# Two tiles of an expert unit turned by one transpose

## The chip, the cores and the metric

The kernel runs on one core of one Trainium2 chip. The metric is the device time of one execution in microseconds (us), the median of three runs. The engines are TensorE (PE, with its weight loads shown apart as PEld), VectorE (DVE), ScalarE (ACT), GpSimd (POOL) and SyncE (SP), which issues DMAs here.

## The reference, cut to what matters

A two-layer transformer-like network over 16 batches of 36 image tokens and 512 text tokens, 64 channels wide. The first layer ends in a mixture of experts: each token goes to one of eight experts by its gate, up to a capacity per expert, and an expert is two products with a relu between:

```python
buf = zeros((E, C, D)).at[idx, pos_safe].set(x, mode='drop')   # E = 8, D = 64
hmid = relu(einsum('ecd,edf->ecf', buf, w1) + b1[:, None, :])  # f = 256
ybuf = einsum('ecf,efd->ecd', hmid, w2) + b2[:, None, :]
y_tok = ybuf[idx, pos_g] * (prb * kept)[:, None]
```

The change concerns how `buf` gets from rows of tokens to columns for the first of these products. All is float32, so the up product is made of a high part and a low remainder of both operands.

## The kernel before, in words

The first layer's attention and gate run batch by batch. GpSimd scatters the normalised tokens into `slots_buf` in HBM, sorted by expert. Then come the experts, in 32 units (`B_STEPS`): for each of the eight experts a unit of 3 tiles of 128 rows (units 0 to 7), then one of 2 (8 to 15), one of 4 (16 to 23) and one of 2 (24 to 31). A unit passes through these steps, and several units are under way at a time:

- `load_unit` (SP, L1098): a DMA brings the unit's rows into `xl`, 128 partitions by t tiles by 64 channels. Four `xl` buffers; the load of a unit waits for the transposes of the unit four before, and stands on SP behind the store (`store_unit`, L1103) of a unit eight before.
- `b_turn` (PE, L1411): t transposes, one a tile, put the 64 channels on partitions 0 to 63 of bank 0 or 1, tile after tile along the columns.
- `b_stack` (ACT, L1578): one activation copies the bank's 64 partitions to `bx`, rounded to the type that TensorE multiplies in one pass: the high part.
- `b_low` (DVE, L1858): one subtraction, bank minus high part, writes the remainder to partitions 64 to 127 of `bx`: the low part.
- `b_up` (PE, L1226 and L1227): for each of two halves j of the hidden width a product with the weight's high part and one with its low part, over all 128 partitions. The weight's rows are held twice, in partitions 0 to 63 and again in 64 to 127, so both parts of the tokens meet the same weights. It ends in bank 2 + j.
- `b_relu` (ACT, L1587): two activations, one for each j. The up product of the next unit waits for them, since the banks are the same.
- `b_down` (PE, L1429), `b_bias` (DVE, L1865), `b_back` (PE, L1436 and L1439), `b_copy` (DVE, L1874 to L1879): the second product, its bias, the transposes back to rows and their copy to `yo`, from where SP stores to `expert_out`.

Each engine's instructions stand in an order that `in_order` makes of due times (`B_START`, `B_STEP` and a lag for each step) and of hand-set shifts (`PE_MOVED`, `ACT_MOVED`, `DVE_MOVED`). The order is fixed when the program is built. Semaphores then hold an instruction until its operands are there, and an engine does not pass an instruction that waits. TensorE also has `fill` products with no result that is used (L1233). Late in the stage VectorE's order has the first steps of the second layer between the units' steps: `mixed` and `mixed_stats` of batch 0. The second layer's work begins on TensorE with the transposes `t4` of batch 0 (L1197), which stand behind the down product of unit 31. GpSimd gathers a batch's expert outputs (L585) when the units that the batch needs are stored.

The second layer has the same pair of steps in the form that the change brings to the experts: `stack5` (L785, L787) copies one half of the partitions, even or odd, and `low5` (L973, L976) subtracts it and writes to the other half.

Of the kernel before, what the change touches and what calls it, by code (L numbers as in the profile page):

```python
# [6 lines left out]
F32 = mybir.dt.float32  # L7
# [3 lines left out]
ALU = mybir.AluOpType  # L11
ACT = mybir.ActivationFunctionType
# [3 lines left out]
P = 128  # L16
NB, N_IMG, N_TXT, D = 16, 36, 512, 64
# [31 lines left out]
XL, YO = 4, 3  # L49
# [94 lines left out]
def early_fusion_kernel(nc, i, out):  # L144
    with ExitStack() as ctx:
# [8 lines left out]
        def sem(name):  # L154
            if name not in sems:
                sems[name] = ctx.enter_context(nc.semaphore(name))
            return sems[name]
# [3 lines left out]
        def bank(k, n=1):  # L161
            return psum[:, 512 * k:512 * (k + n)]
# [20 lines left out]
        for pack, parts in PACKS.items():  # L183
            at = 0
            for name, shape in parts.items():
                cols = math.prod(shape[1:])
# [4 lines left out]
        ident = w["ident"]  # L191
# [41 lines left out]
        def cut(start, k, shape):  # L233
            size = shape[0] * shape[1]
            return early_x[:, start + k * size:start + (k + 1) * size].rearrange("p (a c) -> p a c", a=shape[0])

        at0 = E * RIGHT
        xl = [cut(at0, k, (4, D)) for k in range(XL)]
# [3 lines left out]
        bx = [q[:, 0:512] for q in qst]  # L242
# [576 lines left out]
        def dve_second(dve, first_experts):  # L819
# [264 lines left out]
            for name, b in in_order(DVE_TWO, DVE_MOVED, units(MOE, WEIGH_LAG, "weigh") + tiles(MOE, FINISH_LAG, "finish") + expert_units(B_START, B_STEP, NU, ((0, "b_low"), (3.1, "b_bias"), (4.4, "b_copy"))) + [(B_READY, "second_ready", 0)]):  # L1084
                table[name](b)

        def left(t):
            return LEFT if t > 2 else P

# [102 lines left out]
        banks = Banks()  # L1192
# [31 lines left out]
        def two(pe, dst, parts, rhs, cols=slice(None)):  # L1224

            pe.matmul(dst, parts[0][:, cols], rhs, start=True, stop=False)  # L1226
            return pe.matmul(dst, parts[1][:, cols], rhs, start=False, stop=True)  # L1227
# [11 lines left out]
        def _(pe):  # L1239
# [7 lines left out]
            for k in range(KC):  # L1247
                if k % (KC // PATCH_LOADS) == 0:
                    pe.wait_ge(sem(f"patches_in{k // (KC // PATCH_LOADS)}"), 16)
                for h in range(2):  # L1250
                    last = pe.matmul(bank(h)[h * D:(h + 1) * D, 0:NB * N_IMG // 2], w["tok_w"][:, k, :], patches[:, k, h * NB * N_IMG // 2:(h + 1) * NB * N_IMG // 2],
                                     start=(k == 0), stop=(k == KC - 1))
# [4 lines left out]
            for h in range(2):  # L1257
                pe.wait_ge(sem("img_t"), h + 1)
                for b in range(8 * h, 8 * h + 8):
                    last = pe.transpose(bank(2 + h)[0:N_IMG, (b % 8) * D:(b % 8 + 1) * D], img_t[:, b * N_IMG:(b + 1) * N_IMG], ident[0:D, 0:D])  # L1260
# [143 lines left out]
            def b_turn(u):  # L1404
                e, c, t = B_STEPS[u]
                if u == 0:
                    pe.wait_ge(sem("low_w"), 1)
                pe.wait_ge(sem(f"xl_in{u % XL}"), 16 * (u // XL + 1))
                banks.take(pe, (u % 2,), sem("b_low"), u + 1)
                for k in range(t):  # L1410
                    last = pe.transpose(bank(u % 2)[0:D, k * P:(k + 1) * P], xl[u % XL][:, k, :], ident[:])  # L1411
                last.then_inc(sem("b_turn"), 1)

            def b_up(u):
                e, c, t = B_STEPS[u]
                n = P * t
                pe.wait_ge(sem("b_low"), u + 1)
                for j in range(J):
                    banks.take(pe, (2 + j,), sem(f"b_relu{j}"), u + 1)
                    two(pe, bank(2 + j)[:, 0:n], split["ew1"], bx[u % 2][:, 0:n], slice((e * J + j) * P, (e * J + j + 1) * P)).then_inc(sem(f"b_up{j}"), 1)  # L1420

            def b_down(u):
                e, c, t = B_STEPS[u]
                n = P * t
                banks.take(pe, (4 + u % 2,), sem("b_by"), u + 1)
                for j in range(J):
                    pe.wait_ge(sem(f"b_relu{j}"), u + 1)
                    for h, (a, z) in enumerate(((0, left(t)), (left(t), n))):
                        last = pe.matmul(bank(4 + u % 2)[h * D:(h + 1) * D, 0:z - a], w["ew2"][:, e * J + j, :], bg[u % 2][:, j, a:z], start=(j == 0), stop=(j == J - 1))  # L1429
                last.then_inc(sem("b_down"), 1)  # L1430
# [15 lines left out]
        def _(act):  # L1446
# [122 lines left out]

            def b_stack(u):  # L1570
                e, c, t = B_STEPS[u]
                n = P * t
                if u == 0:
                    act.wait_ge(sem("low_moe"), 1)
                act.wait_ge(sem("b_turn"), u + 1)
                if u >= 2:
                    act.wait_ge(sem("b_up1"), u - 1)
                act.activation(bx[u % 2][0:D, 0:n], bank(u % 2)[0:D, 0:n], ACT.Identity).then_inc(sem("b_bx"), 1)  # L1578

            def b_relu(u):  # L1580
                e, c, t = B_STEPS[u]
# [21 lines left out]
        def _(dve):  # L1603
# [249 lines left out]

            def b_low(u):
                e, c, t = B_STEPS[u]
                n = P * t
                dve.wait_ge(sem("b_bx"), u + 1)
                dve.tensor_tensor(bx[u % 2][D:P, 0:n], bank(u % 2)[0:D, 0:n], bx[u % 2][0:D, 0:n].bitcast(F32), ALU.subtract).then_inc(sem("b_low"), 1)  # L1858

            def b_bias(u):  # L1860
                e, c, t = B_STEPS[u]
                dve.wait_ge(sem("b_down"), u + 1)
                if u >= 2:
                    dve.wait_ge(sem("b_back"), u - 1)
                dve.tensor_scalar(by[u % 2][:, 0:left(t)], bank(4 + u % 2)[:, 0:left(t)], w["eb2"][:, e:e + 1], None, ALU.add).then_inc(sem("b_by"), 1)  # L1865
# [104 lines left out]
```

## Time and profile before

| what | value |
|---|---|
| median of three runs | 792.42 us (791.33 to 793.26) |
| the profiled execution's own time | 789.72 us |
| its span, first to last instruction | 787.2 us |
| granted TensorE clock over the span | 0.953 of full speed |
| busy over the span: PE, PEld | 709.7 us (90%), 482.2 us (61%) |
| busy over the span: DVE, ACT, POOL | 615.9 us (78%), 452.5 us (57%), 433.9 us (55%) |

Times in a trace are microseconds from the first instruction. An engine is busy while an instruction runs on it; a wait is the idle time ahead of an instruction, put down to the instruction that ended it. Instructions on an engine may overlap a little, so the start of the next one and the length of one are different things. The profiled execution is a single one, and a sum made in its times is carried over to the median by the difference of the two.

### The profile page before, as it was taken

Reading aid. Unit: us, or ns where it says so; the run is one execution under the profiler, and the core shown is the slowest. Engines: PE = TensorE matmul, PEld = TensorE weight load, DVE = VectorE, ACT = ScalarE, POOL = GpSimd, SP = SyncE. Lnnn points to the kernel's source line nnn. Section 1 sums busy time; section 2 is a strip of 40 time slices with the busy share of each in tenths; the row PEclk is TensorE's granted clock in tenths of the full one; section 3 lists DMA queues with packets and bytes.
Section 4 is the critical chain, followed back from the end, with each engine's and each line's share of the span. In section 5 each row is a group of like instructions: output and inputs, shape, how many; then the busy total and the mean of one; then the engine's idle time right before and its main releaser. Section 6 shows DMA issues by size and latency. Waiting matters only on the chain. (4 is left out here: it accounts for less than half of the span.)

```text
span 787.2 us, 15797 instructions
## 1 busy us (share of the span) xinstructions
PE 709.7 (90%) x4619; PEld 482.2 (61%) x4619; DVE 615.9 (78%) x2308; ACT 452.5 (57%) x956; POOL 433.9 (55%) x469
## 2 busy tenths in 40 slices
PE   4799999998997899975788999999999999999994
PEld 3577767666764567653456666666666666666672
DVE  5668899999889555676779998899899999875421
ACT  2466656654651256652246777766676676677552
POOL 6464337774666600247728777778677764323321
PEclk9799999999998899996689999999999999999997
DMA  7910001000000023320022320323331232333020
GB/s 256 372 48 14 12 12 23 19 21 6 5 4 4 14 61 91 95 58 14 9 61 62 67 60 17 66 61 66 67 68 39 38 66 59 66 67 66 23 51 14
DMA packets 58272, 43.69 MB, mean 56 GB/s; under 512 B 26924, under 2 KB 53308, under 8 KB 57932
## 3 DMA queue, kind: packets, MB, share of 16 engines
q1 hardware_dynamic: 50300, 36.38, 18.2%
q0 software_dynamic: 7168, 4.13, 2.6%
q10 hardware_dynamic: 720, 2.18, 0.7%
q8 instruction: 38, 0.62, 0.4%
q14 instruction: 46, 0.38, 0.2%
HBM read 31.66 MB, written 13.47 MB: 57 GB/s over the span
## 5 line engine op out<-in xcount | busy, mean ns | idle before, releaser
L803 ACT ACTIVATE scratch<-psum,fb 128x512 f32<-128x512 f32 (+2 forms) x288 | 171.8, 666 | 55.7 <-PE psum L1227 41.9
L716 PE MATMUL psum<-scratch,w_fw 128*64 128x256 f32 (+2 forms) x1152 | 136.6, 376 | 1.7 <-DVE prob L1066 0.9
L585 POOL DMA_INDIRECT uu<-expert_out,slot_i x80 | 86.2, 1077 | 86.1 <-DMA expert_out<-X 65.8
L626 POOL TENSOR_TENSOR prob<-prob,scratch 128x256 f32<-128x256 f32 (+2 forms) x126 | 80.8, 641 | 94.4 <-DVE scratch L1066 90.9
L1165 POOL DMA_INDIRECT slots_buf<-xt,slot_i x80 | 81.0, 1013 | 51.6 <-issue 32.7
L716 PEld LDWEIGHTS psum<-scratch,w_fw 128*64 128x64 f32 x1152 | 78.5, 136 | 41.8 <-issue 11.3
L1151 POOL DMA_INDIRECT emb<-in_table,w_ids x64 | 63.0, 985 | 54.8 <-DVE stats L1597 36.2
L1226 PE MATMUL psum<-kh,fw_hi 128*128 128x512 f32 x176 | 78.0, 443 | 3.5 <-ACT scratch L803 3.5
L1493 ACT ACTIVATE prob<-psum 128x292 f32<-128x292 f32 (+1 forms) x160 | 55.2, 397 | 40.0 <-PE psum L1294 39.8
L1066 DVE SCALAR_TENSOR_TENSOR scratch<-psum,w_fb,X 128x256 f32<-128x256 f32 (+1 forms) x119 | 54.0, 461 | 25.6 <-PE psum L716 24.5
L1227 PE MATMUL psum<-kh,fw_lo 128*128 128x512 f32 x176 | 70.4, 400 | 0.0
L1293 PE MATMUL psum<-qst,kh 128*128 128x292 f32 (+1 forms) x160 | 53.7, 349 | 3.0 <-DVE kl L1727 2.3
L1303 PE MATMUL psum<-prob,vv 128*64 128x256 f32 (+1 forms) x320 | 50.1, 411 | 0.6 <-ACT prob L1493 0.5
L1597 DVE BATCH_NORM_STATS2 stats<-H 128x6 f32<-128x64 f32 x320 | 46.7, 213 | 3.5 <-ACT H L1461 2.0
L1226 PE MATMUL psum<-kl,fw_hi 128*128 128x512 f32 (+2 forms) x112 | 45.8, 414 | 2.4 <-ACT scratch L803 2.4
L1226 PEld LDWEIGHTS psum<-kh,fw_hi 128*128 128x128 f32 x176 | 33.6, 191 | 20.5 <-ACT scratch L803 8.9
L1294 PE MATMUL psum<-qst,kl 128*128 128x292 f32 (+1 forms) x160 | 43.3, 292 | 0.0
L1587 ACT ACTIVATE scratch<-psum,w_eb 128x256 f32<-128x256 f32 (+2 forms) x64 | 31.9, 550 | 17.4 <-PE psum L1227 17.2
L1227 PE MATMUL psum<-kl,fw_lo 128*128 128x512 f32 (+2 forms) x112 | 41.8, 378 | 0.0
L1293 PEld LDWEIGHTS psum<-qst,kh 128*128 128x128 f32 x160 | 30.7, 192 | 17.6 <-issue 9.1
L1221 PE MATMUL psum<-xs,w_pack_attn 128*128 128x256 f32 (+1 forms) x128 | 38.7, 428 | 2.8 <-DVE qst L1722 2.2
L1233 PE MATMUL psum<-ones_b 128*128 128x512 bf16 x132 | 38.3, 432 | 0.7 <-ACT scratch L803 0.7
(267 smaller groups left out, 1639.6 us busy)
## 6 DMA issues: line engine op xcount, KB each, us to landing
X<-share_buf SPq DMA_DIRECT2D x32, 512.0 KB, 5.9
slots_buf<-zeros SPq DMA_DIRECT2D x8, 352.0 KB, 4.8
expert_out<-zeros SPq DMA_DIRECT2D x8, 352.0 KB, 4.5
out<-H SPq DMA_DIRECT2D x16, 128.0 KB
X<-in_patches ACTq DMA_DIRECT2D x3, 576.0 KB, 6.6
slots_buf<-xt,slot_i POOLq DMA_INDIRECT x80, 2.2
uu<-expert_out,slot_i POOLq DMA_INDIRECT x80, 2.6
emb<-in_table,w_ids POOLq DMA_INDIRECT x64
```

The lines of the kernel that those rows point to most:

```text
L585: pool.indirect_dma_start(yg[b % 2][0:rows, s, :], None, expert_out, bass.IndirectOffsetOnAxis(slot_i[0:rows, b, (s + 1) % SLOTS:(s + 1) % ...
L626: pool.tensor_tensor(total[t % 2][:, 0:z], total[t % 2][:, 0:z], part[m % PARTS][:, 0:z], ALU.add).then_inc(sem("summed"), 1)
L716: last = pe.matmul(bank(6 + n % 2)[h * D:(h + 1) * D, 0:z], w["fw2"][:, e * J + j, :], hid[(J * n + j) % (J * UNITS)][:, h * z:(h + 1) * z ...
L803: act.activation(hid[m % (J * UNITS)][:, 0:z], bank(2 + m % 4)[:, 0:z], ACT.Gelu, bias=fb1[:, e * J + j:e * J + j + 1]).then_inc(sem("gelu ...
L1066: dve.scalar_tensor_tensor(out=dst[:, 0:z], in0=bank(6 + n % 2)[:, 0:z], scalar=w["fb2"][:, e:e + 1], in1=tile_share(t, e)[:, 0:z], op0=AL ...
L1151: pool.indirect_dma_start(emb[b % 2][:, t, :], None, i["table"], bass.IndirectOffsetOnAxis(w["ids"][:, b * TXT + t:b * TXT + t + 1], 0)).t ...
L1165: pool.indirect_dma_start(slots_buf, bass.IndirectOffsetOnAxis(slot_i[0:rows, b, (s + 1) % SLOTS:(s + 1) % SLOTS + 1], 0), xt3[b % XT3][0: ...
L1226: pe.matmul(dst, parts[0][:, cols], rhs, start=True, stop=False)
L1227: return pe.matmul(dst, parts[1][:, cols], rhs, start=False, stop=True)
L1293: pe.matmul(dst, kh[b % 2][:, at(s):at(s) + P], q_side, start=True, stop=False)
L1303: last = pe.matmul(bank(6)[h * D:(h + 1) * D, 0:z], vv[b % 2][:, s, :], prob[s][:, FIRST[h]:FIRST[h] + z], start=(s == 0), stop=(s == SLOT ...
L1493: act.activation(prob[s][:, FIRST[h]:FIRST[h] + z], bank(SCORE[h])[:, 0:z], ACT.Relu, scale=SCALE).then_inc(sem("relu"), 1)
```

## The change

`b_turn` takes two neighbouring tiles at a time, 128 columns of `xl`, through one transpose. The first tile of a pair comes out on partitions 0 to 63 and the second on 64 to 127, in the same 128 columns of the bank; a third tile without a partner comes out alone on 0 to 63. `b_stack` copies each half of the partitions by an activation of its own, to the same partitions of `bx`, and to the columns of the even tiles or of the odd ones. `b_low` subtracts each half and writes it to the other half of the partitions in the same columns. So in `bx` a tile of even number has its high part below and its low part above, and one of odd number the other way round. `b_up` waits for both low parts, and so does the next taker of the bank.

```diff
+        def of_parity(cols, t, h):
+            return cols.rearrange("c (k h p) -> c k h p", h=2, p=P)[:, 0:(t + 1 - h) // 2, h, :]
+
+        def turned_half(u, t, h):
+            return bank(u % 2)[h * D:(h + 1) * D, 0:(t + 1 - h) // 2 * P].rearrange("c (k p) -> c k p", p=P)
...
-                banks.take(pe, (u % 2,), sem("b_low"), u + 1)
-                for k in range(t):
-                    last = pe.transpose(bank(u % 2)[0:D, k * P:(k + 1) * P], xl[u % XL][:, k, :], ident[:])
+                banks.take(pe, (u % 2,), sem("b_low"), 2 * (u + 1))
+                for k in range(0, t, 2):
+                    two_tiles = min(2, t - k)
+                    last = pe.transpose(bank(u % 2)[0:two_tiles * D, k // 2 * P:(k // 2 + 1) * P], xl[u % XL][:, k:k + two_tiles, :].rearrange("p t c -> p (t c)"), ident[:])
...
-                pe.wait_ge(sem("b_low"), u + 1)
+                pe.wait_ge(sem("b_low"), 2 * (u + 1))
...
-                act.activation(bx[u % 2][0:D, 0:n], bank(u % 2)[0:D, 0:n], ACT.Identity).then_inc(sem("b_bx"), 1)
+                for h in range(2):
+                    act.activation(of_parity(bx[u % 2][h * D:(h + 1) * D], t, h), turned_half(u, t, h), ACT.Identity).then_inc(sem("b_bx"), 1)
...
-                dve.wait_ge(sem("b_bx"), u + 1)
-                dve.tensor_tensor(bx[u % 2][D:P, 0:n], bank(u % 2)[0:D, 0:n], bx[u % 2][0:D, 0:n].bitcast(F32), ALU.subtract).then_inc(sem("b_low"), 1)
+                for h in range(2):
+                    high, other = slice(h * D, (h + 1) * D), slice((1 - h) * D, (2 - h) * D)
+                    dve.wait_ge(sem("b_bx"), 2 * u + h + 1)
+                    dve.tensor_tensor(of_parity(bx[u % 2][other], t, h), turned_half(u, t, h), of_parity(bx[u % 2][high], t, h).bitcast(F32), ALU.subtract).then_inc(sem("b_low"), 1)
```

## Rows read from the trace of the kernel before

**Rows 1.** The page, chain that ended last: shares of the span by engine.
```profile
PE 16%; DVE 2%; ACT 2%; issue 1%; POOLq 0%; POOL 0%; DVEq 0%; ACTq 0%
```

**Rows 2.** Windows late in the experts' stage: busy us and instructions by engine, PEclk, DMA.
```profile
335.00:340.00 5.00, 5.00 (x50) 3.96 (x49) 4.33 (x16) 3.09 (x9) 0.00 (x0) 1.00 0.27 81
```

**Rows 3.** Waits in 275 to 350 us: us in total, times, longest.
```profile
ACT scratch L1587 <- PE psum L1227: 17.2, 19, 2.1
```

**Rows 4.** Groups of lines by form, 275 to 350 us: busy us, mean ns, idle.
```profile
L1411 PEld LDWEIGHTS psum<-w_pack_first,X 128*64 128x64 f32 x88 | 8.5, 111 | 4.3 <-issue 2.6 <-DMA X<-slots_buf 0.4
...
L1436 PEld LDWEIGHTS psum<-w_pack_first,X 128*128 128x128 f32 x32 | 4.4, 140 | 2.5 <-issue 1.5 <-DVE X L1874 0.4 <-DVE X L1879 0.4
```

**Rows 5.** Timeline, TensorE: start us, length us, engine, line, tiles, count.
```profile
310.40 0.63 PE L1411 MATMUL psum<-w_pack_first,X 128*64 128x128 f32 x4
...
310.78 0.48 PE L1226 MATMUL psum<-qst,ew_hi 128*128 128x512 f32 x1
...
319.96 0.27 PE L1439 MATMUL psum<-w_pack_first,X 128*128 128x128 f32 x1
...
320.07 0.27 PE L1436 MATMUL psum<-w_pack_first,X 128*128 128x128 f32 x1
```

**Rows 6.** Timeline, second layer's halves on ScalarE and VectorE; even ones first.
```profile
379.63 0.18 ACT L787 ACTIVATE kl<-psum 64x36 fp32r<-64x36 f32 x1
379.84 0.38 ACT L785 ACTIVATE kh<-psum 64x256 fp32r<-64x256 f32 x1
...
380.19 0.18 DVE L976 TENSOR_TENSOR kl<-psum,kl 64x36 fp32r<-64x36 f32 x1
380.40 0.43 DVE L973 TENSOR_TENSOR kh<-psum,kh 64x256 fp32r<-64x256 f32 x1
```

**Rows 7.** Timeline, start of the experts' stage; in brackets idle before and releaser.
```profile
277.83 1.01 DVE L1858 TENSOR_TENSOR qst<-psum,qst 64x384 fp32r<-64x384 f32 x2
...
278.44 0.44 PE L1226 MATMUL psum<-qst,ew_hi 128*128 128x384 f32 x1 [0.78 <-DVE qst L1858]
...
279.10 1.05 ACT L1587 ACTIVATE scratch<-psum,w_eb 128x384 f32<-128x384 f32 x2 [0.92 <-PE psum L1227]
...
279.82 0.41 PE L1226 MATMUL psum<-qst,ew_hi 128*128 128x384 f32 x1
...
280.04 0.48 ACT L1578 ACTIVATE qst<-psum 64x384 fp32r<-64x384 f32 x1
```

**Rows 8.** Timeline, ScalarE in the middle of the stage.
```profile
303.94 0.37 ACT L1578 ACTIVATE qst<-psum 64x256 fp32r<-64x256 f32 x1
...
304.81 0.84 ACT L1587 ACTIVATE scratch<-psum,w_eb 128x256 f32<-128x256 f32 x2 [0.50 <-PE psum L1227]
```

**Rows 9.** Timeline, two waits of TensorE among the four-tile units.
```profile
317.96 1.27 ACT L1587 ACTIVATE scratch<-psum,w_eb 128x512 f32<-128x512 f32 x2 [1.62 <-PE psum L1227]
...
319.28 0.19 PEld L1226 LDWEIGHTS psum<-qst,ew_hi 128*128 128x128 f32 x1 [0.22 <-ACT scratch L1587]
...
322.26 0.36 PEld L1411 LDWEIGHTS psum<-w_pack_first,X 128*64 128x64 f32 x4 [0.39 <-DMA X<-slots_buf]
```

**Rows 10.** Timeline, tail of the stage and the second layer's first transposes.
```profile
337.64 0.42 DVE L1876 COPY X<-psum 128x256 f32<-128x256 f32 x1 [0.16 <-PE psum L1439]
...
338.24 0.35 DVE L1865 TENSOR_SCALAR X<-psum,w_eb 128x128 f32<-128x128 f32 x1 [0.17 <-PE psum L1429]
...
340.35 0.42 DVE L1858 TENSOR_TENSOR qst<-psum,qst 64x256 fp32r<-64x256 f32 x1
...
341.17 0.37 PE L1226 MATMUL psum<-qst,ew_hi 128*128 128x256 f32 x1
...
344.09 1.28 ACT L747 ACT_TABLE_LOAD   x1
...
347.01 0.52 PE L1197 MATMUL psum<-w_pack_first,xt 128*128 128x128 f32 x3
```

**Rows 11.** A window behind the stage, columns as in rows 2.
```profile
360.00:365.00 5.00, 3.72 (x15) 2.24 (x16) 3.82 (x14) 0.41 (x1) 3.35 (x4) 0.50 0.11 22
```

More of the change, by code:

```diff
@@ L1571, in b_stack @@
                 e, c, t = B_STEPS[u]
-                n = P * t
                 if u == 0:
@@ L1855, in b_low @@
                 e, c, t = B_STEPS[u]
-                n = P * t
-                dve.wait_ge(sem("b_bx"), u + 1)
-                dve.tensor_tensor(bx[u % 2][D:P, 0:n], bank(u % 2)[0:D, 0:n], bx[u % 2][0:D, 0:n].bitcast(F32), ALU.subtract).then_inc(sem("b_low"), 1)
+                for h in range(2):
+                    high, other = slice(h * D, (h + 1) * D), slice((1 - h) * D, (2 - h) * D)
+                    dve.wait_ge(sem("b_bx"), 2 * u + h + 1)
+                    dve.tensor_tensor(of_parity(bx[u % 2][other], t, h), turned_half(u, t, h), of_parity(bx[u % 2][high], t, h).bitcast(F32), ALU.subtract).then_inc(sem("b_low"), 1)
             def b_bias(u):
```

## The prediction

> **What bounds the kernel now.** The chain that ended last covers only some 21% of the span [rows 1], too little to reach back from the end to the first layer's experts, so their stage is read from three other views. The windows come first: in the experts' stage, 276 to 347 us, TensorE is busy in the whole of such five microseconds as 335 to 340, at a granted clock of 1.00, with VectorE at 4.33 and ScalarE at 3.09 [rows 2]. Then the waits: the longest one between compute engines is ScalarE's for TensorE's up products, 17.2 us in 19 waits [rows 3]; of TensorE's own the longest stands at the start [rows 7]. Last the timeline, for the few places where TensorE does wait: the reader is to see there which instruction ends last, since at those places a shorter TensorE stream buys nothing.
>
> **The change, part by part.** *Removed.* A unit of two, three or four tiles loses one, one or two transposes: 8 + 8 + 8 + 16 = 40 of the 88 [rows 4]. In a stream they cost their pitch, not their length: four of them start at 310.40 and the next product at 310.78, 0.095 us each [rows 5]. A turned pair is 128 columns wide. Such transposes exist already, and start at 319.96 and 320.07, 0.11 us apart [rows 5]. I take 0.105 for one that goes: 40 x 0.105 = 4.2 us, if TensorE is the bound throughout.
>
> On the wide weight load the Trainium skill ("TensorE: Matmul & The Clock Gate", Part 2: What happens when you issue a matmul) says that loading weights takes time in proportion to the stationary operand's columns. By that rule 40 of the 48 that stay would get slower; it makes a rival below, and the pitch of 0.11 in the wide pair speaks against it.
>
> *Added.* Each unit has one more ScalarE and one more VectorE instruction over the same total of columns: 32 of each. The trace has the same split in the second layer. ScalarE takes 0.18 us for 64x36 and 0.38 for 64x256, VectorE 0.18 and 0.43 [rows 6]; on the line between them 64x128 is 0.26 and 0.28. An instruction whose half changes starts only behind the end of the one before: 379.63 + 0.18 = 379.81, start 379.84; 380.19 + 0.18 = 380.37, start 380.40 [rows 6]. In one and the same half they overlap: the experts' copy starts at 280.04, before the two relus, 279.10 + 1.05, have ended [rows 7]. So a two-tile unit costs VectorE 0.28 + 0.03 + 0.28 instead of 0.42, +0.18 us. ScalarE, when relus stand on both sides, pays 0.26 + 0.03 + 0.26 + 0.03 - 0.10 = 0.48 instead of 0.37 - 0.10 - 0.10 = 0.17, +0.31. Wider units come to the same extras. Bounds: at least 0.07 and 0.16, if both halves overlapped as equal halves do; at most 0.28 and 0.38, a whole extra instruction. I take +0.18 and +0.31, since the second layer's rows are the same operations.
>
> The Trainium skill ("ScalarE: Activation LUTs", What ACT_TABLE_LOAD costs) states that back-to-back activations overlap by about 93 ns. The rows show that only where the half stays, and +0.03 where it changes. By the page ScalarE's extra would be about 0.1 per unit and the sum some 0.1 us better.
>
> The two engines now also work in turn: VectorE can subtract the even half while ScalarE copies the odd one. That hides the added copy: a two-tile unit's latency grows from 0.38 + 0.43 = 0.81 only to 0.26 + 0.28 + 0.03 + 0.28 = 0.85. In the middle of the stage it isn't seen: after the copy at 303.94 ScalarE still idles 0.50 us before the next relu, more than the 0.18 by which the copy ends later [rows 8].
>
> *Where the saving is lost.* (a) Start: the first up product waits 0.78 us for VectorE's first low part [rows 7], which gets 0.18 longer: +0.18. The transposes of units 0 to 3 stand ahead of this wait or of the second up product, which at 279.82 follows closely on the first of the two relus, 1.05 us together from 279.10 [rows 7]: 4 x 0.105 lost. (b) The up products of units 19 and, alike, 21 wait 0.22 us for the second relu of the unit before (317.96 + 1.27 = 319.23, start 319.28) [rows 9]; the pair of transposes ahead of each, of units 21 and 23, is lost: 0.42. (c) Smaller joints, such as unit 16's copy just ahead of unit 15's relus, I estimate at 0.12 from the same extras. (d) The load of unit 22 already ends a wait of TensorE of 0.39 us [rows 9]. It is queued on SP behind a store, which waits for VectorE's copies behind the low parts of units 18 and 19: +0.10.
>
> (e) The tail. Units 24 to 31 run beside the first second-layer work on VectorE, which is busy for 4.33 of 5 us [rows 2]. The low parts of units 25 to 27 push its queue by 0.06 to 0.42 us; the idle stretches of 0.16 and 0.17 behind them take up 0.33 of that and close-following instructions, which then overlap by 0.09 each, 0.18; units 28 and 29 add 0.18 each: 0.42 - 0.51 + 0.36 = 0.27. So unit 29's low part ends at 340.35 + 0.42 + 0.27 = 341.04, and its up product starts at 341.10 instead of 341.17 [rows 10]. TensorE could have been 0.55 earlier by then, so of six transposes (26 to 31: 0.63) only about 0.13 reaches the end. There ScalarE's relu of unit 30, the table load at 344.09 and unit 31's relu set when TensorE goes on to the second layer, at 347.01 [rows 10].
>
> *Sum.* Kept: units 4 to 15, 12 x 0.105 = 1.26; units 16 to 20, 10 x 0.105 = 1.05; 22, 0.21; 24 and 25, 0.21; tail 0.13; 2.86 us. Against it (a) 0.18, (c) 0.12, (d) 0.10: 0.40. Net -2.46 us, on the profiled execution 789.72 (span 787.2 and 2.52 around it) = 787.26. That execution is 2.70 us, 0.34%, below the median of the runs shown; on the median 792.42 the forecast is 789.96, say 790.0. What follows, second layer and gathers, I take as shifted whole: the loads and stores it needs come earlier with the units that make them.
>
> **The rivals.** *TensorE's whole saving arrives* (4.2 us: 788.2): for it, TensorE is busy in nearly all windows of the stage; against it, the waits of [rows 7, 9, 10]. *The gain is not kept after the stage* (792.4): behind the stage TensorE idles and its granted clock drops from 1.00 to 0.50, 1.2 GHz, in 360 to 365, where it has 3.72 us of work in five [rows 11]; at the full clock that would be half, so the low level is worth some 0.37 us per microsecond, and if it lasted 6.6 us longer, because it does not move along with the work, the 2.46 would be gone. For it: this ramp is one dependent chain; against: what starts it, TensorE's idle time, moves too. *The wide load costs* (791.2): TensorE still paces the stage, but a pair's turn takes 0.03 us longer, the difference of a narrow and a wide load, 0.111 and 0.140 [rows 4], 40 wide ones x 0.03 = 1.2, leaving 1.3. By the rule of the Trainium skill's "TensorE: Matmul & The Clock Gate" (Part 2: What happens when you issue a matmul) it would go this way. *ScalarE becomes the bound* (794.4, slower): in the 16 two-tile units the relus would start only when the second half is copied, +0.31 - 0.105 = +0.2 each, 3.3; the other units keep 1.26 (units 16 to 20 and 22) + 0.42 (4 to 7) - 0.40 = 1.3; net +2.0. It decides where ScalarE idles less than 0.2 us ahead of its relus; the 0.50 of [rows 8] speaks against it in the middle, the full tail for it.
>
> **How the numbers follow.** About 0.2%, 1.6 us, is what a measurement of this kernel can tell from no change. Forecast 0.52 (its own range 788.6 to 791.3, from the bounds of the added instructions and the pitch; a tenth of it is within 0.2%), whole saving 0.09, gain not kept 0.18, wide load 0.08, ScalarE bound 0.13. Faster: 0.47 + 0.09 = 0.56, and 0.02 of the wide load's spread, 0.58; slower 0.13; the rest, 0.29, the same. Range 787.9 to 793.3: it leaves out most of the slower case and the tip of the best.
>
> **What would show it.** Right: 48 transposes, 40 of them 128 columns wide at a pitch near 0.11; the second half of each copy and subtraction starting about 0.03 us behind the first; the first up product near 278.6 us; TensorE waiting for VectorE's low parts around units 29 and 30; the second layer's first transposes near 344.6 instead of 347.01, and the rest of the span shifted by as much. Wrong: relus that start right behind second halves all through units 8 to 15, a pitch over 0.13, a stage that ends later than 346, or low-clock stretches of another length after it.

## The result, and the profile after

The changed kernel takes 789.33 us (median; 786.20 to 793.73), the kernel before in the same comparison 791.99 us (789.97 to 794.63): a ratio of 0.9965, 95% interval 0.9952 to 0.9979, so 2.7 us faster, with an interval of 1.7 to 3.8. Forecast were 790.0 beside 792.42, 2.4 us. The profiled execution took 787.79 us; its span is 786.0 us, 1.2 less than before's 787.2.

That difference of two spans is not the measure of the change, since other things moved as well. TensorE reached the stage's first transposes at 276.19 us before and at 280.87 after, though the change does not touch the first layer. The granted clock's low stretches there fell elsewhere (the last at 249.6 to 263.3 us before, at 258.9 to 265.7 and 269.1 to 275.9 after); that they are the reason is not shown. So everything below is counted from the first up product of unit 0, and the stage ends with the second layer's first key-value product, 1.1 us behind its first transposes. This is the "stretch" of the expectations. In before it lasts from 278.44 [rows 7] to 348.12:

TensorE's timeline in before (start us, length us, engine, line, operation, tiles, count), the end of the stretch:
```profile
348.12 0.46 PE L1204 MATMUL psum<-w_wkv,ot 128*128 128x256 f32 x1
```
The changed kernel's timeline, all engines, at the stage's start, in its tail and at its end (in brackets idle time before it and what ended it):
```profile
280.87 0.38 PE L1419 MATMUL psum<-w_pack_first,X 128*128 128x128 f32 x2
...
281.35 1.48 ACT L1586 ACTIVATE qst<-psum 64x256 fp32r<-64x256 f32 x4 [4.19 <-PE psum L1419]
...
281.83 1.52 DVE L1867 TENSOR_TENSOR qst<-psum,qst 64x256 fp32r<-64x256 f32 x4 [2.11 <-ACT qst L1586]
...
282.62 0.44 PE L1233 MATMUL psum<-qst,ew_hi 128*128 128x384 f32 x1 [0.51 <-DVE qst L1867]
...
341.96 0.45 DVE L1608 BATCH_NORM_AGGREGATE mv<-stats 128x2 f32<-128x6 f32 x5
342.44 0.61 DVE L1867 TENSOR_TENSOR qst<-psum,qst 64x128 fp32r<-64x128 f32 x2
...
343.10 0.39 PE L1233 MATMUL psum<-qst,ew_hi 128*128 128x256 f32 x1
...
343.60 0.35 DVE L1874 TENSOR_SCALAR X<-psum,w_eb 128x128 f32<-128x128 f32 x1
...
343.98 0.61 DVE L1867 TENSOR_TENSOR qst<-psum,qst 64x128 fp32r<-64x128 f32 x2
...
344.65 0.38 PE L1233 MATMUL psum<-qst,ew_hi 128*128 128x256 f32 x1
...
345.01 0.61 DVE L1867 TENSOR_TENSOR qst<-psum,qst 64x128 fp32r<-64x128 f32 x2
...
345.25 0.84 ACT L1595 ACTIVATE scratch<-psum,w_eb 128x256 f32<-128x256 f32 x2 [0.22 <-PE psum L1234]
...
345.65 0.49 DVE L1883 COPY X<-psum 128x128 f32<-128x128 f32 x2
...
346.11 1.28 ACT L747 ACT_TABLE_LOAD   x1
...
347.40 0.30 ACT L747 ACTIVATE sd<-mv,eps_t 128x5 f32<-128x5 f32 x1
...
347.61 0.82 ACT L1595 ACTIVATE scratch<-psum,w_eb 128x256 f32<-128x256 f32 x2
...
348.38 0.49 DVE L869 TENSOR_TENSOR xt<-zt,rs 128x320 f32<-128x320 f32 x1
...
349.02 0.52 PE L1204 MATMUL psum<-w_pack_first,xt 128*128 128x128 f32 x3
...
350.13 0.45 PE L1211 MATMUL psum<-w_wkv,ot 128*128 128x256 f32 x1
```
The stretch is 348.12 - 278.44 = 69.68 us before and 350.13 - 282.62 = 67.51 after: **the stage is 2.17 us shorter.** From the second layer's first transposes [rows 10] it comes to the same: 347.01 - 278.44 = 68.57 and 349.02 - 282.62 = 66.40. The tail rows read as one chain. VectorE goes from one instruction to the next without idle time (no bracket) up to the low parts of units 29 and 30, which end at 343.05 and 344.59. The up products start 0.05 and 0.06 us behind them. Unit 30's relus follow, then the table load and the root behind it (347.40), which VectorE needs for the second layer's tile `xt`. That tile is done at 348.38 + 0.49 = 348.87, and only then does TensorE go on; unit 31's relus run beside this. From the end of the table load to the second layer's first transposes it is 1.64 us in before [rows 10] and 1.63 here.

The windows of the changed kernel (busy us and instructions on PE, PEld, DVE, ACT, POOL, then PEclk, DMA share, GB/s) answer to [rows 2]. The first has the same times; since the stage starts 4.18 us later here and is some 2.2 us ahead by then, the second covers about the same units:
```profile
335.00:340.00 5.00, 4.98 (x45) 3.42 (x43) 4.64 (x14) 3.70 (x12) 0.00 (x0) 1.00 0.16 52
337.00:342.00 5.00, 4.98 (x48) 3.77 (x46) 4.65 (x18) 3.63 (x11) 0.00 (x0) 1.00 0.22 71
```
By the second VectorE rose from 4.33 to 4.65 us of five and ScalarE from 3.09 to 3.63, while TensorE stayed full. The waits, in 275 to 350 us (us in total, times, longest), say the same: ScalarE's long wait for TensorE shrank from 17.2 us [rows 3] to 10.6.
```profile
ACT scratch L1595 <- PE psum L1234: 10.6, 17, 1.4
```
The groups by form, 275 to 350 us (busy us, mean ns), hold the forecast's new instructions. L1419 is the turn, L1586 the copy, L1867 the subtraction:
```profile
L1867 DVE TENSOR_TENSOR qst<-psum,qst 64x128 fp32r<-64x128 f32 x40 | 11.6, 290 | 1.8 <-ACT qst L1586 0.5
...
L1586 ACT ACTIVATE qst<-psum 64x128 fp32r<-64x128 f32 x40 | 10.8, 269 | 4.5 <-PE psum L1419 2.5 <-PE psum L1234 1.4
L1419 PE MATMUL psum<-w_pack_first,X 128*128 128x128 f32 x40 | 10.4, 293 | 0.0
...
L1419 PEld LDWEIGHTS psum<-w_pack_first,X 128*128 128x128 f32 x40 | 5.1, 140 | 3.7 <-issue 3.0
...
L1419 PE MATMUL psum<-w_pack_first,X 128*64 128x128 f32 x8 | 2.1, 272 | 0.0
```
There are 40 + 8 transposes, and 64x128 takes 0.29 us on VectorE and 0.27 on ScalarE, where 0.28 and 0.26 were read off between two sizes.

### The profile page after: what moved, and what is told of

Its sections match the earlier page's. It is cut to its first block and busy times, and to the rows that moved or that the text cites. A ratio compares the mean times of both kernels' runs of the same rounds, so it can differ in the third digit from the quotient of the medians.

```text
span 786.0 us, 15781 instructions
## 1 busy us (share of the span) xinstructions
PE 706.5 (90%) x4579; PEld 477.5 (61%) x4579; DVE 619.7 (79%) x2340; ACT 457.9 (58%) x988; POOL 432.9 (55%) x469
## 5 line engine op out<-in xcount | busy, mean ns | idle before, releaser
L716 PEld LDWEIGHTS psum<-scratch,w_fw 128*64 128x64 f32 x1152 | 78.4, 136 | 42.7 <-issue 11.0
L1595 ACT ACTIVATE scratch<-psum,w_eb 128x256 f32<-128x256 f32 (+2 forms) x64 | 31.9, 550 | 11.1 <-PE psum L1234 10.6
```

The source lines that it names most:

```text
L716: last = pe.matmul(bank(6 + n % 2)[h * D:(h + 1) * D, 0:z], w["fw2"][:, e * J + j, :], hid[(J * n + j) % (J * UNITS)][:, h * z:(h + 1) * z ...
```

## Where the 2.17 us come from, unit by unit

Start of a unit's first up product, counted from unit 0's, less the same in before (us): -0.29 under up4 means that unit 4's up product comes 0.29 us earlier. The stage is so regular that two profiles of one kernel agree here to 0.04. TensorE issues the transposes of units 20 to 26 ahead of the up products of the unit two before.

```
                  up4   up8   up12  up16  up18  up19  up20  up21  up22  up23  up24  up26  up28  up29  up30
after            -0.29 -0.55 -0.96 -1.39 -1.96 -1.96 -2.15 -2.15 -2.23 -2.24 -2.32 -2.43 -2.40 -2.25 -2.17
after_again      -0.30 -0.56 -0.97 -1.39 -1.97 -1.96 -2.16 -2.16 -2.25 -2.26 -2.34 -2.45 -2.44 -2.29 -2.21
removed_alone    -0.29 -0.55 -0.96 -1.33 -1.88 -1.87 -2.06 -2.06 -2.14 -2.19 -2.30 -2.41 -2.61 -2.69 -2.81
turned_twice      0.03  0.09  0.12  0.22  0.31  0.31  0.33  0.33  0.36  0.40  0.39  0.41  0.45  0.49  0.52
pairs_4_to_22    -0.29 -0.55 -0.96 -1.38 -1.96 -1.95 -2.15 -2.15 -2.15 -2.15 -2.15 -2.15 -2.15 -2.15 -2.15
pairs_to_25      -0.29 -0.55 -0.96 -1.38 -1.96 -1.95 -2.14 -2.14 -2.23 -2.25 -2.22 -2.21 -2.21 -2.21 -2.10
turned_six_times  1.35  2.72  4.51  7.22  9.92 10.63 11.48 11.48 11.41 11.40 11.32 11.22 11.23 11.37 11.45
tail_copies_on_s -0.29 -0.55 -0.96 -1.38 -1.96 -1.96 -2.15 -2.15 -2.23 -2.25 -2.33 -2.42 -2.41 -2.26 -2.17
```

In the change (after) the shift grows to 2.15 us at unit 20 and to 2.43 at unit 26, and shrinks again to 2.17 at unit 30. The experiments below, whose names stand at the lines (tail_copies_on_s is tail_copies_on_scalar), take this apart.

## The experiments

Theory A says that TensorE paces the stage, that the transposes that went are the gain, and that the added instructions lie beside it until VectorE is full in the tail. The table holds, of each kernel, the stretch, the span of its profile, the span less the stretch, and the ratio of times to before's runs in the same comparison with its 95% interval.

```
                        stretch  span   span-stretch  ratio
before                   69.68   787.2   717.5
after                    67.51   786.0   718.5        0.9965 (0.9952 to 0.9979)
turned_twice             70.29   787.9   717.6        0.9977 (0.9953 to 1.0001)
removed_alone            66.87   786.8   719.9        0.9908 (0.9882 to 0.9934)
pairs_4_to_22            67.53   785.7   718.2        0.9936 (0.9911 to 0.9961)
same_half                69.72   790.2   720.5        one run, 792.24 us
before_again             69.68   786.7   717.0        0.9990 (0.9965 to 1.0015)
after_again              67.48   784.5   717.0        0.9937 (0.9914 to 0.9960)
pairs_to_25              67.57   786.0   718.4        0.9973 (0.9952 to 0.9994)
turned_six_times         81.14   800.8   719.7        1.0129 (1.0097 to 1.0162)
before_six_more          70.52   791.6   721.1        1.0008 (0.9987 to 1.0030)
after_two_us_more        69.65   792.4   722.8        0.9983 (0.9963 to 1.0002)
same_half_timed          69.76   791.8   722.0        0.9999 (0.9981 to 1.0017)
tail_copies_on_scalar    69.12   789.1   720.0        0.9988 (0.9974 to 1.0003)
```

**The added part alone.**
```diff
                     two_tiles = min(2, t - k)
-                    last = pe.transpose(bank(u % 2)[0:two_tiles * D, ...
+                    for _ in range(two_tiles):
+                        last = pe.transpose(bank(u % 2)[0:two_tiles * D, ...
```


> The change's split copies and subtractions, with each pair of tiles turned twice: TensorE issues 88 transposes again, as before. Theory A (TensorE paces the stage, the 40 transposes that went are the gain, the added instructions lie beside it): from the first up product to TensorE's first second-layer instruction behind the stage 69.7 to 70.2 us, where before has 69.68 and after 67.51; the time within 0.1% of before's, 791.5 to 793. Rival B (the gain comes from VectorE and ScalarE working in turn on the two halves, or from behind the stage): 67.5 us and after's 789.3. Rival C (ScalarE, with its added 0.31 us per unit, paces): 71 us or more, 793.5 or more.

The end of its stage, and its start, on TensorE:
```profile
281.71 0.44 PE L1233 MATMUL psum<-qst,ew_hi 128*128 128x384 f32 x1 [0.40 <-DVE qst L1868]
...
352.00 0.46 PE L1211 MATMUL psum<-w_wkv,ot 128*128 128x256 f32 x1
```
The stretch is 70.29 us, 0.61 above before's and 0.09 above theory A's bounds. With the old number of transposes the gain is gone, which ends rival B for the stage, and 70.29 is short of rival C's 71. The time does not follow: 790.56 us lies under theory A's 791.5 to 793 (the ratio's interval just reaches 1.0001). This is taken up below, under what lies outside the stage.

**The removed part alone.** One copy and one subtraction per unit, as many columns as in before; both read the even tiles' rows twice.
```diff
-                for h in range(2):
-                    act.activation(of_parity(bx[u % 2][h * D:(h + 1) * D], t, h), turned_half(u, t, h), ACT.Identity)...
+                half = P * t // 2
+                src, high = bs(bank(u % 2)[0:D, 0:half], 2), bx[u % 2][0:D, 0:2 * half].rearrange("c (k n) -> c k n", k=2)
+                act.activation(high, src, ACT.Identity).then_inc(sem("b_bx"), 2)
...
```


> The change's 48 transposes, with one copy and one subtraction per unit over the old number of columns (both read the even tiles' turned rows twice, so the odd tiles' rows are left out of the experts' input). Theory A: the same stretch 66.3 to 66.8 us, 0.7 to 1.2 less than after, because the pairs of units 21, 23 and 25 and of the tail no longer lose theirs to the added instructions; the time 788.2 to 789.0. Rival B (the halves in turn bring the gain): 67.5 us or more, no faster than after. If the tail's end is set by ScalarE's relus and table load alone and not by VectorE's added work: units 24 to 31 take as long as in after, and the stretch is about 67.0.

TensorE, start and end of the stretch:
```profile
281.43 0.45 PE L1233 MATMUL psum<-qst,ew_hi 128*128 128x384 f32 x1 [0.48 <-DVE qst L1868]
...
348.30 0.67 PE L1211 MATMUL psum<-w_wkv,ot 128*128 128x256 f32 x2
```
66.87 us, 2.81 below before, 0.07 above theory A's bounds. The two parts add up: -2.81 + 0.61 = -2.20, and the whole change brought -2.17. The unit table shows where they part: up to unit 24 this kernel and the change agree within 0.1 (the change is ahead, if anything), so the added instructions cost nothing there; from unit 26 on the change gives 0.26 back while this one gains 0.40 more. One detail of the expectation was wrong: the shift stands still from up18 to up19 and from up20 to up21 here too, where the pairs of 21 and 23 are turned, so it is not the added work that loses them. The time, 786.04 us, lies under theory A's 788.2 to 789.0 and is again lower than the stage explains; the odd tiles' rows being left out, its second layer works on other numbers.

**Pairs only where they were expected to pay, and the cut in the tail.**
```diff
+        def paired(u):
+            return 4 <= u <= 20 or u == 22        # pairs_to_25: u < 26
...
+                for k in range(0, t, 2) if paired(u) else range(t):
```


> Pairs are turned in units 4 to 20 and 22 alone; the other units (0 to 3, 21, 23 to 31) go the old way, one transpose per tile, one copy, one subtraction. Theory A: the stretch is 67.1 to 67.5 us, no longer than after's 67.51, since those units' pairs brought nothing; the time 0 to 0.5 us below after's. Rival D (every unit's pairs count, and what after lost went elsewhere): 36 removed transposes less 22 gives 69.68 less 2.3, about 67.4 to the middle, and units 24 to 31 longer than after by 0.6, together 68.1; the time 0.5 us above after's.

> Pairs are turned in units 0 to 25, the two-tile units 26 to 31 go the old way. Theory A (in the tail VectorE's added work, not TensorE, sets the end, and takes back 0.26 us of what had been gained by unit 24): the stretch keeps the 2.43 us that it has gained at unit 24's down product, 69.68 - 2.43 = 67.25 us, 0.26 below after's; the time 0.3 us below after's, too little to be seen in the times. Rival F (the loss there comes from the unit before, as the pairs up to 25 push VectorE's queue already): 67.4 to 67.6 us.

The first has a stretch of 67.53 us, 0.03 above the upper bound of theory A and far from rival D's 68.1: the 16 transposes that the other 14 units save in the change bring 0.02 us in all. In the table its line stands at -2.15 from unit 20 to the end. Its time, 789.23 us, is 0.1 below after's 789.33 of another comparison. The second missed: 67.57 instead of 67.25. Its gain at unit 24 is 2.22, not 2.43, because the last 0.21 there belongs to the turns of units 26 and 27, which TensorE issues ahead of the up products of 24 and 26. That was misread when the expectation was written, and it makes 0.21 of the miss of 0.32. The other 0.11 is lost between units 29 and 30, where the kernel with pairs up to 22 loses nothing; rival F is not excluded for this part. In the tail the turns of 26 to 31 thus bring 0.2 at unit 26, of which 0.06 are left at the end (67.51 against 67.57). The time, 790.62, is 2.0 us above the repeated change's in the same comparison, where 0.3 below was expected; the two intervals overlap.

**Equal halves.** The kernel before, copy and subtraction each cut in two by columns in one half of the partitions.
```diff
+                m = (t + 1) // 2 * P
+                for a, z in ((0, m), (m, n)):
+                    act.activation(bx[u % 2][0:D, a:z], bank(u % 2)[0:D, a:z], ACT.Identity).then_inc(sem("b_bx"), 1)
...
```


> The kernel before, its 88 transposes kept, with each copy and subtraction cut in two by columns, both parts in the same half of the partitions (VectorE waits for both copies). Theory A: the second part overlaps the first, starting 0.08 to 0.10 us before its end on both engines, where the change's halves start about 0.03 us behind it. Rival: it is the small tile and not the changed half that keeps two instructions apart, and the second part starts behind the first here too. The stretch 69.7 to 70.3 us.

> The kernel before, 88 transposes, with copies and subtractions cut in two by columns in the same half of the partitions, now timed. Its stretch was 69.72 us against before's 69.68. Theory A: ratio 0.999 to 1.002. Rival E (the split itself gains outside the stage): 0.996 to 0.9985.

The timelines of ScalarE and VectorE in a two-tile unit, first of this kernel:
```profile
306.67 0.42 ACT L1580 ACTIVATE qst<-psum 64x128 fp32r<-64x128 f32 x2
...
307.36 0.48 DVE L1862 TENSOR_TENSOR qst<-psum,qst 64x128 fp32r<-64x128 f32 x2
```
and then of the change:
```profile
307.27 0.56 ACT L1586 ACTIVATE qst<-psum 64x128 fp32r<-64x128 f32 x2
308.02 0.84 ACT L1595 ACTIVATE scratch<-psum,w_eb 128x256 f32<-128x256 f32 x2 [0.20 <-PE psum L1234]
...
307.64 0.61 DVE L1867 TENSOR_TENSOR qst<-psum,qst 64x128 fp32r<-64x128 f32 x2
```
Two tiles of the same size take 0.42 and 0.48 us in one half and 0.56 and 0.61 across the halves. Over all 32 units the second starts 0.10 us before the first's end on ScalarE and 0.08 on VectorE when the half stays, and 0.025 and 0.031 behind it when it changes. So it is the changed half, not the small tile. For VectorE the Trainium skill has it as a rule ("VectorE: DVE Perf Modes", Two Vector instructions with no wait between them): an instruction whose input or output starts in another quadrant (32 partitions) than the last one that read or wrote the same memory starts only when all earlier ones have finished. The trace agrees in 32 of 32 units, whether ScalarE's second half ended just before or over 0.5 us before. On ScalarE the runs show the same. Timed, the split alone shows no difference: 0.9999 (0.9981 to 1.0017).

**A larger dose, and the same stage length by another way.**
```diff
+                    for _ in range(6 if 4 <= u <= 22 and two_tiles == 2 else 1):      # turned_six_times
+                    for _ in range(3 if 4 <= u <= 13 and k == 0 else 1):              # after_two_us_more
+                    for _ in range(2 if 8 <= u <= 13 and k == 0 else 1):              # before_six_more, on before
                         last = pe.transpose(...
```


> The changed kernel with each pair of units 4 to 22 turned six times: 26 x 5 = 130 more transposes of 128 columns. Theory A (TensorE paces the stage there, and what follows is shifted whole): at a pitch of 0.11 us 14.3 us, less what the waits of units 21 and 23 swallow (0.2 to 0.4 each): the stretch 81.2 to 81.6 us, the time 13.5 to 14.2 us above after's, about 803. Rival G (another engine has nearly as much to do, so that TensorE's extra work is partly hidden): under 79 us. Rival H (the low-clock stretches behind the stage do not move along, so part of a shift is swallowed there): 81.4 us in the stage, but less than 12 us in the time.

> The changed kernel, with the first pair of units 4 to 13 turned three times: 20 more transposes of 128 columns, 20 x 0.11 = 2.2 us, which gives back what the change has shortened the stage by. Theory A: stretch 69.6 to 69.8 us as in before, ratio to before 0.999 to 1.002. Rival E (the change gains 1 us or more outside the stage): the same stretch, but a ratio of 0.996 to 0.9985.

> The kernel before, with the first tile of units 8 to 13 turned twice: six more narrow transposes and nothing else. Theory A (what follows the stage is shifted whole): stretch 69.68 + 0.6 = 70.3 us, the length that the kernel with all pairs turned twice has, and a time 0.1% above before's, ratio 0.999 to 1.003. Rival S (what lies outside the stage changes with the moment at which the stage ends, so that a stage 0.6 us longer costs nothing or gains): ratio 0.996 to 0.999, as in the kernel with all pairs turned twice (0.9977).

The first adds 130 transposes: the stretch grows by 81.14 - 67.51 = 13.63 us, 0.105 each, just under theory A's bounds. At 0.11 each it would be 14.3; 0.39 of the 0.67 that are missing are lost at unit 19's up product, where the stage waits for relus (the table's step there is 0.71 for ten transposes). The time is 15.4 us above the repeated change's in the same comparison, over the 13.5 to 14.2 expected, and 1.29% (0.97 to 1.62) above before's, where the stretch alone, 81.14 - 69.68, makes 1.45%. So TensorE paces the middle of the stage (rival G falls), and what follows is shifted whole within the interval (rival H falls). The second brings the stretch back to 69.65 us; its ratio 0.9983 (0.9963 to 1.0002) has its middle in rival E's range but covers most of both, and decides nothing. The third lengthens the stretch by 0.84 us, more than the 0.6 expected (six transposes at 0.14), and the time by 0.08%: the interval, 0.9987 to 1.0030, only touches rival S's 0.996 to 0.999, so a longer stage is hardly faster by itself.

**Less work for VectorE in the tail.** The copies of the finished rows of units 26 to 31 go to ScalarE.
```diff
             def b_copy(u):
+                if u >= 26:
+                    return
...
+                act.activation(to[:, 0:2, :], src[:, 0, :, :], ACT.Identity).then_inc(sem("b_yo"), 1)
```


> The changed kernel, with the copies of the finished rows of units 26 to 31 (0.29 us each) moved from VectorE to ScalarE. Theory A (in the tail VectorE's queue sets the end; without the added subtractions the stretch was 66.87 us, with them 67.5): 6 x 0.29 = 1.7 us less for VectorE in 340 to 350 us takes the stretch to 66.9 to 67.3 us, 0.2 to 0.6 below after's. Rival C (ScalarE's relus and table load set the end there): 67.5 us or more, since ScalarE gets 6 x 0.26 more. The time within 0.15% of after's either way.

The tail of this kernel, with VectorE's last low part first:
```profile
344.30 0.61 DVE L1876 TENSOR_TENSOR qst<-psum,qst 64x128 fp32r<-64x128 f32 x2
...
344.83 0.28 ACT L1604 ACTIVATE X<-psum 128x128 f32<-128x128 f32 x1 [0.51 <-PE psum L1444]
...
345.00 0.83 ACT L1595 ACTIVATE scratch<-psum,w_eb 128x256 f32<-128x256 f32 x2
...
347.66 0.33 PE L1444 MATMUL psum<-w_pack_first,X 128*128 128x128 f32 x1 [1.27 <-ACT X L1604]
...
348.95 0.55 PE L1204 MATMUL psum<-w_pack_first,xt 128*128 128x128 f32 x3
...
350.31 0.28 ACT L1604 ACTIVATE X<-psum 128x128 f32<-128x128 f32 x1 [0.40 <-DMA expert_out<-X]
350.49 0.41 ACT L765 ACTIVATE ot<-psum 128x292 f32<-128x292 f32 x1
...
351.04 0.45 PE L1211 MATMUL psum<-w_wkv,ot 128*128 128x256 f32 x1 [1.18 <-ACT ot L765]
```
The stretch is 69.12 us, 1.6 longer than after's, where theory A had it 0.2 to 0.6 shorter: a miss. But the edit could not test theory A. All six copies stand behind VectorE's last low part: in the change the first of them starts at 345.65, that low part ends at 345.62. Nothing was taken off VectorE ahead of a low part, and the table's line is after's up to unit 30. The 1.6 us come from the copies' new place. One stands ahead of unit 30's relus, which start 345.00 - 281.92 = 63.08 us into the stretch instead of 345.25 - 282.62 = 62.63. Others behind the table load keep TensorE waiting for 1.27 us, and the first transposes come 0.63 later in all. The last copy waits 0.40 us for a store, ahead of the copy at L765 that the key-value product needs, and that product comes 2.09 us behind the first transposes instead of 1.11. So rival C's number came out, from copies and not from relus; that VectorE's queue sets the low parts of units 29 and 30 rests on the tail rows of the change, and on the kernel without added instructions, where VectorE idles 0.23 us ahead of unit 30's low part and the stage ends 0.64 us earlier. No version that does all the work has a stage shorter than the change's by more than two profiles of one kernel differ.

**What lies outside the stage.** By the stretches alone after should be 0.27% faster than before, and was 0.35% (0.21 to 0.48). In the second comparison it was 0.63% (0.40 to 0.86), and three other kernels built on the change also lie below what their stretches give: the pairs turned twice 0.23% faster where +0.08% was due, the removed part alone 0.92% where 0.35%, the pairs of units 4 to 22 0.64% where 0.27%. The other seven hold it in their intervals. The profiles do not settle where this would be: the span less the stretch runs from 717.0 to 722.8 us among the kernels that contain the change and from 717.0 to 722.0 among those that don't. What differs most behind the stage is one low-clock stretch. First the repeated profile of before, then the repeated one of the change (window, then columns as above); their stages end at 348.0 and 348.8:
```profile
403.00:410.00 7.00, 7.00 (x23) 4.62 (x25) 3.99 (x22) 3.09 (x6) 1.53 (x2) 0.51 0.04 6
```
```profile
403.00:410.00 7.00, 6.73 (x43) 4.59 (x43) 6.23 (x29) 4.54 (x9) 1.55 (x2) 1.00 0.12 18
```
In these seven us TensorE has work nearly throughout in both (7.00 and 6.73 us) and starts 23 products at a granted clock of 0.51, 1.2 GHz for nearly all of it, against 43 at 2.4. From the stretch's end to the last instruction before needs 439.1 us, before_again 438.7, after 435.8, after_again 435.7. But the removed part alone needs 438.5, with 0.52 in 400 to 410 us, and the pairs turned twice 435.9, with 1.00 in 403 to 410. So it goes neither with the number of transposes nor with the length of the stage. What it does go with is the low clock: in five of the fourteen profiles the stretches at the low clock behind the stage, by the trace's record of the granted clock, total 38.5 to 39.4 us, and that part takes 435.4 to 435.9; in the other nine they total 41.5 to 49.8, and it takes 437.5 to 441.0. The five all contain the change (after, its repeat, the pairs turned twice and both kernels with pairs in part); of the nine four do. The expectations for the repeats had rival E at 439 behind the stage for before and at 435.9 for the change, and scatter anywhere from 435.8 to 439.1: 438.7 and 435.7 are rival E's numbers. The repeat's ratio, 0.9937, missed the expected 0.995 to 0.998.

A part of the difference lies outside the span. From each execution's time, less its span, 1.8 to 1.9 us are left in every execution of eight of the nine timed kernels with the change, and 1.9 to 3.0 in the pairs turned twice. The kernels without the change have 1.8 to 3.1, and before's executions 2.4 to 2.6 on average in each of three comparisons. So some 0.6 to 0.8 us were saved ahead of the first or behind the last profiled instruction; the profiles do not reach there, and why is open.

Taken together, the nine kernels with the change lie 0.23%, 1.8 us, below their stretches on average, the three without it 0.05% below theirs. Three of the four that lie furthest below, the pairs turned twice, the removed part alone and the pairs of units 4 to 22, stand beside one and the same set of before's runs, whose median, 793.71, is the highest of four (791.99, 792.87 and 792.80 the others), and one of the three leaves out rows. A gain of the change outside the stage (rival E) of up to some 2 us is thus neither shown nor excluded; but for the part outside the span its place stays open.

## Why the prediction was right, and where it was not

**What bounds the stage: right.** Added transposes lengthen it by 0.105 us each (turned_six_times; 0.107 in after_two_us_more), and the added instructions without the removed ones cost 0.61 in all.

**Pitch, and the wide weight load: right.** Of the change's own wide turns four run in a row at 0.11 us, 283.43 + 3 x 0.11 + 0.27 = 284.03:
```profile
283.43 0.60 PE L1419 MATMUL psum<-w_pack_first,X 128*128 128x128 f32 x4
```
A wide load takes 0.140 us where the narrow one had 0.111 [rows 4], and it isn't seen in the stream: the rival had 0.03 for each of 40, while the pairs turned twice, with 80 wide loads, lose only 0.33 up to unit 20, added instructions and pitch included. 

**Units 4 to 22: nearly right.** Predicted 1.26 + 1.05 + 0.21 - 0.12 - 0.10 = 2.30 us; measured 2.15 at unit 21's up product, in the change and in the kernel that pairs only there. A transpose that goes is worth 0.09 rather than 0.105. The 0.12 of (c) was put down to the added instructions and was not paid: the kernel without them is no further ahead, 2.06 us. The 0.10 for the load of unit 22 wasn't paid either, and [rows 9] had been misread there. The same 0.39 us stand ahead of its turn in the change, where that load is issued at 320.82 and lands 2.1 us later, 1.6 us before the turn. They are idle time of the weight loads alone; the products before run on until 322.61 + 1.95 = 324.56. The pair arrives whole: the shift grows from 1.96 to 2.15 us at unit 20's up product, ahead of which it is turned.
```profile
322.61 1.95 PE L1437 MATMUL psum<-scratch,w_ew 128*64 128x256 f32 x16
...
324.49 0.20 PEld L1419 LDWEIGHTS psum<-w_pack_first,X 128*128 128x128 f32 x2 [0.39 <-issue]
```

**The lost pairs: right for units 0 to 3, 21 and 23**: the kernel without the first four's pairs has the same line in the table, and the shift stands still from up18 to up19 and from up20 to up21, ahead of which these pairs are turned. ScalarE's relus are the reason in the kernel without added instructions too, as forecast: the second weight load of unit 19's up product waits 0.21 us for them in both, 0.22 before [rows 9].

**ScalarE's and VectorE's extras: right.** A two-tile unit's subtractions take 0.61 us instead of 0.42, +0.19 where 0.18 was forecast. Its copies on ScalarE take 0.56 (307.27, shown above) instead of 0.37 [rows 8], also +0.19. Where relus follow at once, as here, they start 0.02 us behind the second half's end, 321.34 + 0.77 = 322.11, instead of 0.10 before it, which makes 0.31, as forecast:
```profile
321.34 0.77 ACT L1586 ACTIVATE qst<-psum 64x256 fp32r<-64x256 f32 x2
322.13 1.27 ACT L1595 ACTIVATE scratch<-psum,w_eb 128x512 f32<-128x512 f32 x2
```
In the middle ScalarE's idle time ahead of the relus falls from 0.50 [rows 8] to the 0.20 us shown above. Of these 0.30 the copies are 0.19; the rest is TensorE's, whose faster stream brings the relus sooner: they start 1.47 us apart, 308.02 to 309.49, where before's had 1.58, 304.81 to 306.39.
```profile
309.49 0.84 ACT L1595 ACTIVATE scratch<-psum,w_eb 128x256 f32<-128x256 f32 x2 [0.19 <-PE psum L1234]
```
```profile
306.39 0.84 ACT L1587 ACTIVATE scratch<-psum,w_eb 128x256 f32<-128x256 f32 x2 [0.49 <-PE psum L1227]
```
The relus are not late for it, so the slower rival, ScalarE as the bound, did not come: its price was right and its cover held.

**The start: not paid.** 0.18 us were set for VectorE's longer first low part. In after TensorE came last, not VectorE, which had idled 2.11 us; from the first transposes to the first product it is 282.62 - 280.87 = 1.75 us, and in before_six_more, where before's instructions start as late, 282.06 - 280.28 = 1.78. Where VectorE is last, as in [rows 7], no run of the change tells.

**The tail: the step that failed.** Forecast for units 24 to 31 were 0.21 + 0.13 = 0.34 us kept; measured is 2.17 - 2.15 = 0.02. The mechanism was nearly the forecast's: TensorE waits for the low parts of units 29 and 30, VectorE is full, and the table load follows; behind it TensorE waits for VectorE's `xt` and not for unit 31's relus. The size was off. The 0.13 does not follow from the forecast's own working, which has unit 29's up product 0.07 earlier; unit 30's up product waits for VectorE too, and unit 25's pair, turned ahead of unit 23's up products, was lost to the second relu of unit 22, which ends at 331.71 us. TensorE's weight load for the second of them:
```profile
331.76 0.19 PEld L1233 LDWEIGHTS psum<-qst,ew_hi 128*128 128x128 f32 x1 [0.22 <-ACT scratch L1595]
```
Without the added instructions the stage would have ended 2.17 - 2.81 = 0.64 us earlier.

**Sum.** Forecast -2.46 us, -2.64 of it from the first up product on; the stretch has -2.17, the start 0, the times -2.7. From the first up product on three errors make the 0.47: 24 transposes at 0.09 instead of 0.105 (0.37 less), the tail (0.32 less), and (c) and (d), which were not paid (0.22 more). The start, 0.18, goes the other way too. The forecast also took the 2.52 us around before's profiled span as unchanged; around after's it is 1.79. So it is partly luck that the forecast's 2.4 lies as close to the 2.7 of the times as it does.

That the rest is shifted whole fits the large dose of turned_six_times; for the 2 us of the change itself the runs do not settle it. One of the forecast's own signs of being wrong, low-clock stretches of another length behind the stage, did show: they total 42.7 us in before's profile and 39.0 in after's. It went the other way than the rival feared. That rival, in which the gain is not kept behind the stage, is refuted: the times have at least as much as the stage.

## What to carry to other kernels

Count a removed instruction at its pitch in the stream, and only where the stream is what the stage waits for: of 40 transposes 24 paid here, at 0.09 us each. Before splitting work into halves, look for the places where the receiving engine's queue is full; there the split took back what the other engine gained, and pairs brought 0.02 us. To judge 2 us in 790, measure the stage between two instructions of it: that agreed to 0.04 us between profiles, while one kernel's executions scattered by 5 to 10 us.

## What the hardware showed unasked

An activation or vector instruction whose half of the partitions differs from the last one's starts 0.025 and 0.031 us behind its end, where one in the same half starts 0.10 and 0.08 us before it. The untouched first layer ends at 276.1 and 276.2 us in the two profiles of before (first transposes of the stage), and anywhere from 279.5 to 281.3 in the twelve of the other kernels. One program, same_half, needed 437.5 and 440.7 us behind the stage in two profiles.
